# Loads and first projections of a local attention laid over the end of the stage before, and a third tensor read into three buffers

**Profiler page.** How to read it: one execution, slowest core, us unless ns; L and a number is a source line. 1 busy time by engine, 2 the same in 40 slices (tenths; PEclk the granted TensorE clock), 3 DMA queues, 4 the chain that set the end, 5 groups by cost and what they waited for, 6 DMA issues and landing times.

```text
span 5319.0 us, 107745 instructions; the slowest of 8 cores (5299.1 to 5319.0 us)
## 1 busy us (share of the span) xinstructions
PE 4742.9 (89%) x40928; PEld 2492.0 (47%) x41648; DVE 2146.2 (40%) x3152; ACT 2824.3 (53%) x3385; POOL 1528.2 (29%) x1510
## 2 busy tenths in 40 slices
PE   6999999999999996698969999996899879999997
PEld 3555555555555553355534444442455534444443
DVE  1122222222223122577743333331677734566554
ACT  3999999999999994355521111110455511111111
POOL 0000000000000000566653222220666755556652
PEclk9999999999999998799979999998899989999998
DMA  6001010001000011322293112214122492333333
GB/s 112 2 10 33 10 33 10 33 10 41 6 29 26 9 33 52 68 80 66 84 185 76 48 50 65 64 44 100 32 81 81 109 176 64 96 108 107 112 109 99
DMA packets 203446, 339.65 MB, mean 64 GB/s; under 512 B 23148, under 2 KB 69228, under 8 KB 201920
## 3 DMA queue, kind: packets, MB, share of 16 engines
q1 hardware_dynamic: 118496, 223.60, 13.4%
q0 software_dynamic: 66016, 75.56, 9.7%
q10 hardware_dynamic: 18432, 33.56, 2.2%
HBM read 309.65 MB, written 98.57 MB: 77 GB/s over the span
## 4 chain that ended last, share of the span: by engine, by line
PE 51%; ACT 24%; issue 7%; DVE 7%; DMA 5%; POOL 3%; POOLq 1%; ACTq 1%; another core or an unknown queue 0%; DVEq 0%; SPq 0%
ACT P L476 23%; PE PS L1275 22%; PE PS L1291 7%; PE PS L616 5%; PE PS L266 3%; PE PS L289 3%; PE PS L304 2%; PE PS L709 2%; POOLq L185 1%; PE PS L668 1%; PE PS L641 1%; DVE XC L1181 1%; DMA XA<-xA 1%; PE PS L698 1%; PE PS L730 1%
## 5 line engine op out<-in xcount | busy, mean ns | idle before, releaser
L476 ACT ACTIVATE P<-PS 128x1024 bf16<-128x1024 f32 x2048 | 1906.1, 1075 | 61.2 <-PE PS L289 56.1
L1275 PE MATMUL PS<-H2B,W1S 128*128 128x512 bf16 x5395 | 1191.1, 380 | 32.9 <-POOLq L185 26.2
L304 PE MATMUL PS<-VVT,P 128*128 128x65 bf16 x16384 | 828.1, 194 | 89.4 <-issue 58.6
L304 PEld LDWEIGHTS PS<-VVT,P 128*128 128x128 bf16 x16384 | 771.5, 98 | 276.5 <-issue 32.3
L1275 PEld LDWEIGHTS PS<-H2B,W1S 128*128 128x128 bf16 x5504 | 539.1, 98 | 679.5 <-issue 32.7
L289 PE MATMUL PS<-QV,KV 64*128 64x512 bf16 x4096 | 805.9, 385 | 21.4 <-ACT P L476 17.4
L1386 ACT ACTIVATE GTMP<-PS,B1G 128x512 f32<-128x512 f32 (+1 forms) x352 | 241.9, 687 | 928.2 <-PE PS L1275 886.3
L1291 PE MATMUL PS<-ACTB,W2S 128*128 128x512 bf16 x2759 | 610.5, 379 | 37.6 <-DVE R L1328 34.6
L1318 DVE SCALAR_TENSOR_TENSOR ACTB<-PS,B1A,GTMP 128x512 bf16<-128x512 f32 (+1 forms) x352 | 263.6, 749 | 785.9 <-PE PS L1275 755.4
L965 ACT ACTIVATE PX<-PS 128x1024 bf16<-128x1024 f32 (+3 forms) x312 | 309.5, 992 | 335.7 <-PE PS L709 313.3
L616 PE MATMUL PS<-WQKV,HT 128*128 128x512 bf16 x1454 | 352.9, 388 | 120.9 <-POOL HT L1061 107.5
(11 more groups left out here) (149 smaller groups left out, 5262.4 us busy)
## 6 DMA issues: line engine op xcount, KB each, us to landing
W1S<-w POOLq DMA_DIRECT2D x20, 1024.0 KB, 51.7
RT<-xT SPq DMA_DIRECT2D x8, 2048.0 KB, 10.7
xA<-RT SPq DMA_DIRECT2D x64, 256.0 KB, 2.1
XRW<-xA SPq DMA_DIRECT2D x8, 2048.0 KB, 8.9
xB<-XRW SPq DMA_DIRECT2D x64, 256.0 KB, 2.8
R<-xB SPq DMA_DIRECT2D x64, 256.0 KB, 3.9
xC<-R SPq DMA_DIRECT2D x64, 256.0 KB, 2.4
XRW<-xC SPq DMA_DIRECT2D x8, 2048.0 KB, 9.0
```

The lines of the kernel that those rows point to most:

```text
L304: m = pe.matmul(PS[:, ab + qs * 65:ab + qs * 65 + 65], P4[kc % 4][:, g * 512 + qs * 128:g * 512 + qs * 128 + 128], VVT[p % 2][:, g * 2080 ...
L476: a.activation(P4[B % 4][:], PS[:, c0:c0 + 1024], AF.Exp, scale=1.0 / 1024.0).then_inc(p_exp, 1)
L1275: m = pe.matmul(PS[:, b:b + 512], W1S[:, wa:wa + 128], H2B[:, mc * 512:mc * 512 + 512], start=(mc == 0), stop=(mc == 7))
```

**Old kernel.**

| what | value |
|---|---|
| time, median of 3 executions | 5316.87 us (5315.49 to 5684.35) |
| profiled execution, its own time | 5320.57 us |
| its span, slowest core (all cores 5299.1 to 5319.0) | 5319.0 us |
| granted TensorE clock, mean of the span on each core | 0.959 to 0.964 |
| TensorE matmul busy | 4742.9 us (89%) |
| ScalarE, VectorE, GpSimd busy | 2824.3, 2146.2, 1528.2 us |
| L476, exponential 128x1024 of the first attention | x2048, mean 1075 ns |
| L289, its scores (TensorE) | x4096, busy 805.9 us |
| L304, its product with the values (TensorE) | x16384, busy 828.1 us |
| ScalarE activations in the window of rows 3 | 43 |
| L1291, down matmuls of both MLPs | x2759 recorded, busy 610.5 us |
| L616, q, k, v projections of both local attentions | x1454 recorded, busy 352.9 us |
| TensorE before L616, waiting for the zeroed column of HT (POOL L1061), two waits | 107.5 us |

**Reference program.**

```python
x = layernorm(x + attention(x))            # 16 heads of 64, over a raw reshape of the projections
y = x                                      # 8 x 4096 x 1024, float32
for l in (0, 1):
    h = shift_token(y)                     # the upper 512 channels come from the token before
    q, k, v = split(h @ wqkv[l], 3)        # 8 heads of 64
    q, k = l2norm(q) * q_scale[l], l2norm(k) * k_scale[l]
    q, k = rotary_xpos(q, k)               # tables of cos, sin and a position-dependent scale
    y = y + local_attention(q, k, v) @ wo[l]      # windows of 512, looking one window back
    h = layernorm(shift_token(y)) * ln_g[l] + ln_b[l]
    a, g = split(h @ w1[l] + b1[l], 2)     # 2 x 2730
    y = y + (a * gelu(g)) @ w2[l] + b2[l]
out = layernorm(x + y)
```

**Modification.**

- The loads of the local attention's weights, first two windows and tables (`"load"`, `"tables"`) are issued in the last pass of the first attention for the first local attention, and once the last chunk's up steps are done for the second.
- For the second local attention the first eight projection units (k and q of the first window, `"lead"`), their norms and the rotation of the keys (`"keys"`) also move ahead of the fence: TensorE does the units between the down tiles 4 and 5 of the last chunk of the first MLP. The first local attention runs them after its fence, as before.
- The rotary tables get memory of their own, below offset 122176 of the region, and the first attention's buffers are laid out anew, so that the last pass uses nothing that the loads write over.
- The matmuls without use are left out of the last pass of the first attention.
- In the second MLP XA is read into three buffers, XA and the two GELU buffers GTMP, which lie unused during the down tiles; ScalarE waits for them before the next chunk's first two GELUs.

The new memory layout and the repeated changes of signatures are left out of the diff.

```diff
                 kind, i = us[f // 8]
                 if kind == "no":
-                    idle_mm(p, qb, i, f % 8)
+                    if p < 7:
+                        idle_mm(p, qb, i, f % 8)
                 else:
...
             load_x(q)
+        g.wait_ge(fl_mm, place("vt", 7, 7) + 1)
+        g.wait_ge(x1_out, 16 * 8 * 2)
+        f1_pool(g, 0, xS["xA"], xS["xB"], "load")
     def s1_sp(s):
...
             s.dma_start(RT[:].rearrange("p (m t) -> p m t", t=512),
                         col3(xT_h, 512 * q, 512 * q + 512)).then_inc(xr_in, 16)
+            if q == 7:
+                s.wait_ge(fl_ev, place("qk", 7, 15) + 1)
+                s.wait_ge(s_mm, 256 * 7)
+                f1_sp(s, 0, xS["xA"], xS["xB"], "tables")
             for mc in range(8):
...
             m.then_inc(f_pv, 1)
-        for u in lead_units(l):
+        if part == "lead":
+            for u in lead_units(l)[:8]:
+                unit(u)
+            return
+        for u in lead_units(l)[8:]:
             unit(u)
...
             v.tensor_tensor(r, PS[:, UB[bank]:UB[bank] + 512], r, ALU.add).then_inc(f_res, 1)
+        W0 = 8 * l
+        if part == "tables":
+            v.wait_ge(tb_in, 16 * 6 * (l + 1))
+            tables(T1K, T2K, TRW[2], TRW[3], KSC, 1.0)
+            tables(T1Q, T2Q, TRW[0], TRW[1], QSC, 8.0)
+            return
+        if part == "norms":
+            for which in (0, 1):
+                for tt in range(4):
+                    square_sum(W0, which, tt)
+                inverse_norm(W0, which)
+            return
         for i in range(3):
...
             v.memset(MXC[i][:], NEG).then_inc(mx_none, 1)
         v.wait_ge(mx_none, 2 * l + 2)
-        v.wait_ge(tb_in, 16 * 6 * (l + 1))
-        tables(T1K, T2K, TRW[2], TRW[3], KSC, 1.0)
-        W0 = 8 * l
-        for tt in range(4):
-            square_sum(W0, 0, tt)
-        tables(T1Q, T2Q, TRW[0], TRW[1], QSC, 8.0)
-        inverse_norm(W0, 0)
-        for tt in range(4):
-            square_sum(W0, 1, tt)
-        inverse_norm(W0, 1)
         for which in (0, 1):
...
                          AF.Exp).then_inc(f_exp, 1)
-        for n, u in enumerate(lead_units(l)):
+        if part == "lead":
+            for n, u in enumerate(lead_units(l)[:8]):
+                drain(u)
+                if n == 4:
+                    norm(8 * l, 0)
+            norm(8 * l, 1)
+            return
+        for u in lead_units(l)[8:]:
             drain(u)
-            if n == 4:
-                norm(8 * l, 0)
-            if n == 8:
-                norm(8 * l, 1)
         for W in range(8 * l, 8 * l + 8):
...
             m.then_inc(sel, 1)
-        g.dma_start(WQKV[:].rearrange("p (m c) -> p m c", c=1536),
-                    ffn_h[l]["wqkv"].rearrange("(m p) c -> p m c", p=128)).then_inc(wqkv_in, 16)
-        load_h(8 * l)
-        load_h(8 * l + 1)
-        g.wait_ge(ht_in[0], 32 * (4 * l + 1))
-        g.memset(HT[0][:].rearrange("p (m t) -> p m t", t=512)[:, 4:8, 0:1], 0.0).then_inc(ht0, 1)
+        if part == "load":
+            g.dma_start(WQKV[:].rearrange("p (m c) -> p m c", c=1536),
+                        ffn_h[l]["wqkv"].rearrange("(m p) c -> p m c", p=128)).then_inc(wqkv_in, 16)
+            load_h(8 * l)
+            load_h(8 * l + 1)
+            g.wait_ge(ht_in[0], 32 * (4 * l + 1))
+            g.memset(HT[0][:].rearrange("p (m t) -> p m t", t=512)[:, 4:8, 0:1],
+                     0.0).then_inc(ht0, 1)
+            return
+        if part == "keys":
+            for r in range(8):
+                rotate(8 * l, 0, r // 4, r % 4)
+            return
         g.dma_start(WOF[:].rearrange("p (m c) -> p m c", c=1024),
                     ffn_h[l]["wof"].rearrange("(m p) c -> p m c", p=128)).then_inc(wof_in, 16)
-        for which in (0, 1):
-            for r in range(8):
-                rotate(8 * l, which, r // 4, r % 4)
+        for r in range(8):
+            rotate(8 * l, 1, r // 4, r % 4)
         kb = (0, 1, 2, 3, 4, 5, 5, 6)
...
                         halves(g, "ln", 8 * l)
-    def f1_sp(s, l, x_in, x_out):
+    def f1_sp(s, l, x_in, x_out, part):
         f = ffn_h[l]
-        for t, h in ((TRW[2], tab_h["ci"]), (TRW[3], tab_h["si"]), (KSC, f["ksrep"]),
-                     (TRW[0], tab_h["cs"]), (TRW[1], tab_h["ss"]), (QSC, f["qsrep"])):
-            s.dma_start(t[:], h).then_inc(tb_in, 16)
+        if part == "tables":
+            for t, h in ((TRW[2], tab_h["ci"]), (TRW[3], tab_h["si"]), (KSC, f["ksrep"]),
+                         (TRW[0], tab_h["cs"]), (TRW[1], tab_h["ss"]), (QSC, f["qsrep"])):
+                s.dma_start(t[:], h).then_inc(tb_in, 16)
+            return
         for w in range(8):
...
     def rows(j):
         return 128 if j < 20 else 106 if j == 20 else 64
+    def xa_place(C, ct):
+        b = (0, 1, 2, 0, 1, 2, 1, 0)[ct]
+        return (XA, GTMP[0], GTMP[1])[b], a_in[b], 16 * ((3, 3, 2)[b] * (C - 8) + (1, 1, 1, 2, 2, 2, 3, 3)[ct])
...
             for ct in range(8):
                 down(C, ct)
+                if C == 7 and ct == 4:
+                    f1_pe(pe, 1, None, None, "lead")
         if l == 1:
...
                                    ALU.add, ALU.add).then_inc(x3_res, 1)
             if l == 1:
-                v.wait_ge(a_in, 16 * (k - 63))
+                xa, landed, count = xa_place(C, ct)
+                v.wait_ge(landed, count)
                 v.wait_ge(x3_res, k + 1)
                 y = r[:] if C < 15 else YF[:, 512 * ct:512 * ct + 512]
-                v.tensor_tensor(y, r[:], XA[:], ALU.add).then_inc(y_add, 1)
+                v.tensor_tensor(y, r[:], xa[:], ALU.add).then_inc(y_add, 1)
...
                 if C == 15:
                     last_apply(14, ct)
+                if C == 7 and ct == 2:
+                    f1_dve(v, 1, None, None, "tables")
+                if C == 7 and ct == 4:
+                    f1_dve(v, 1, None, None, "norms")
         if l == 1:
...
                 if C > 0 or j >= 2:
                     a.wait_ge(act_ok, 22 * C + j - 1)
+                if C > 8 and j < 2:
+                    a.wait_ge(y_add, 8 * (C - 9) + (7, 6)[j])
...
             if c < 7:
                 rstd(a, "ln", C + 1)
+        if l == 0:
+            f1_act(a, 1, None, None, "lead")
         if l == 1:
...
                     sum_tile(g, kind, q, i)
                 halves(g, kind, q)
+        if l == 0:
+            g.wait_ge(w1_mm, 43 * 8)
+            for k in (13, 14, 15):
+                g.wait_ge(r_out[k % 3], 16 * (k // 3 + 1))
+            f1_pool(g, 1, xS["xC"], xS["xD"], "load")
+            f1_pool(g, 1, xS["xC"], xS["xD"], "keys")
...
         def load_a(C, ct):
-            k, c = 8 * C + ct, C % 8
-            if k >= 65:
-                s.wait_ge(y_add, k - 64)
-            s.dma_start(XA[:], xS["xA"][ct * 128:ct * 128 + 128,
-                                        512 * c:512 * c + 512]).then_inc(a_in, 16)
+            c = C % 8
+            xa, landed, count = xa_place(C, ct)
+            if ct == 0 and C > 8:
+                s.wait_ge(y_add, 8 * (C - 8))
+            elif ct in (1, 2):
+                s.wait_ge(act_ok, 22 * (C + 1))
+            elif ct > 2:
+                s.wait_ge(y_add, 8 * (C - 8) + (0, 1, 2, 4, 3)[ct - 3] + 1)
+            s.dma_start(xa[:], xS["xA"][ct * 128:ct * 128 + 128,
+                                        512 * c:512 * c + 512]).then_inc(landed, 16)
...
                 load_y(14, 0)
                 load_y(14, 1)
+            if l == 1:
+                load_a(C, 1)
+                load_a(C, 2)
+            if C == 7:
+                s.wait_ge(w1_mm, 43 * 8)
+                f1_sp(s, 1, xS["xC"], xS["xD"], "tables")
             for ct in range(8):
-                if l == 1 and ct < 7:
-                    load_a(C, ct + 1)
+                if l == 1 and ct < 5:
+                    load_a(C, (3, 4, 5, 7, 6)[ct])
                 if C < 15:
...
             fence(g, 1)
             for l in (0, 1):
-                f1_pool(g, l, *x4[2 * l])
+                if l == 0:
+                    f1_pool(g, l, *x4[2 * l], "keys")
+                f1_pool(g, l, *x4[2 * l], "main")
                 fence(g, 2 * l + 2)
```

More of the change, by code:

```diff
@@ L85, in build_nc @@
     WV = nxt("WV", (128, 8 * D), BF16)
+    XPT = [nxt(f"XPT{i}", (128, 4096), BF16) for i in (0, 1)]
+    QV = [nxt("QV0", (128, 4096), BF16)]
+    KV = [nxt("KV0", (128, 4096), BF16)]
+    VVT = [nxt("VVT0", (128, 2 * 2080), BF16)]
+    UNS = [nxt("UNS0", (128, 4096), BF16)]
+    BQR = nxt("BQR", (128, D), F32)
+    BKR = nxt("BKR", (128, D), F32)
+    EARLY = 122176
+    assert cur[0] <= R0 + EARLY
+    cur[0] = R0 + EARLY
     WOA = nxt("WOA", (128, 8 * D), BF16)
[L87 to L90, removed]
+    QV.append(nxt("QV1", (128, 4096), BF16))
+    KV.append(nxt("KV1", (128, 4096), BF16))
+    VVT.append(nxt("VVT1", (128, 2 * 2080), BF16))
     P4 = [nxt(f"P{i}", (128, 1024), BF16) for i in range(4)]
     ATOK = [nxt(f"ATOK{i}", (128, 512), BF16) for i in (0, 1)]
```

(41 more changed lines are left out.)

**Effect.** The kernel now needs 1.4% less time.

| what | before | after |
|---|---|---|
| time, median | 5317.1 us | 5246.6 us (5245.2 to 5248.0, 4 runs) |
| ratio of the two | | 0.9859, 95% interval 0.9838 to 0.9880 |
| spans of the cores in the profiled execution | 5299.1 to 5319.0 us | 5228.4 to 5243.5 us |
| granted TensorE clock, by core | 0.959 to 0.964 | 0.966 to 0.970 |

The kernel is 1.4% faster, some 71 us; the sum had said 98 us.

A forecast was written before the change was run, and what follows sets the result against it. The prediction took loads to bound the kernel at both stage ends around a local attention, with TensorE standing still. Gains of 44 + 26 + 28 = 98 us gave 5219 us, stated as 5222, range 5203 to 5262 us.

The forecast's parts named there:

- First end: First local attention's start: loads move into the first attention's last pass, projections start right after the fence; 44 us gained.
- Second end: First MLP's end into second local attention: loads and first projections run among the last down tiles; 26 us gained.
- Second MLP: Down tiles: TensorE waits 34.6 us for VectorE, which waits 49.3 us for XA; reading two ahead gains 28 us.
- The rival, a falling clock in the last pass: First attention's last pass: without useless matmuls TensorE's clock halves, up to 170 us, about 5390 us; slower by over 2%: 0.03.
- The 3 us kept back: Forecast 5222 us instead of the sum's 5219, since GpSimd and VectorE would run beside each other more.

**Why the prediction was right in its range and wrong in one term.**

The forecast was 5222 us, from a sum of 44 + 26 + 28 us, with a range of 5203 to 5262 us; 5246.6 us was measured. The range held by its width: one of the three terms was missing almost whole, and the range reached 40 us above the forecast where the miss was 25. The main cause of the gain is that two stretches in which TensorE stood still for loads were filled: the loads of the first local attention now run beside the first attention's last pass, and those of the second, with its first projections, beside the first MLP's last chunk. With the first put back alone the kernel took 46 us more (one execution, no interval), with the second put back alone 22 us more (ratio to the kernel before 0.9901 instead of 0.9859, with intervals that just touch; 19 to 29 us by its stages). The third part of the change, the second MLP's three buffers for XA (the second tensor that is added to each output tile), gave 4 to 5 us on the mean of the eight cores.

- **First end, loads gone from the start of the first local attention, 44 us said: right.** TensorE's 42.5 us on the load of the first window are gone; it starts 0.5 us after the fence. The stage became 41 to 47 us shorter.
- **Second end, loads and first projections under the first MLP's last tiles, 26 us said: right in size.** Measured 19 to 28 us by stages. Only 18 us of idle TensorE were counted on, and there were 24: the window's load took 46.7 us instead of the 42 counted, and a residual's load went out behind 4 MB of tables and landed after 31.5 us instead of about 4. The Trainium skill, "DMA: Bandwidth & Descriptors", section "Queues, rings and completion order", says that on each DMA engine the descriptors of a hardware queue's ring are consumed in order. The trace agrees: the residual behind the tables took 31.5 us, the next one, with the tables done and the other queue's loads still running, 8.5 us. The late residual cost little, since TensorE had to wait for the window anyway.
- **Second MLP, 28 us said for reading XA ahead into three buffers: wrong, 3 to 7 us.** The step that failed was to read a wait of TensorE for VectorE and a wait of VectorE for XA as one chain. They lay in different tiles. TensorE stops before tiles 5 and 6 of a chunk, for the residuals of tiles 3 and 4, and between the residuals of tiles 0 and 5 VectorE has no idle time at all: residual, addition and a quarter of the next chunk's layer norm take it 7.4 us in each of tiles 1 to 3 against TensorE's 4.75 us. The waits for XA, 49 us, begin at tile 5, when VectorE has caught up. With the three buffers alone the kernel took 0.9987 of the time before (0.9962 to 1.0013), and TensorE's wait was 22.8 us on core 3 and 22.8 to 34.6 us over the eight cores, both as before. With the quarters of the norm behind tiles 0, 1, 3 and 5 instead of 0 to 3, and nothing else, TensorE's wait fell from 28.5 to 4.1 us on core 3 and the kernel took 26 us less. With GpSimd's sums beside those quarters cut to 8 of 512 columns, a tile took VectorE 5.0 us, TensorE did not stop, and the second MLP took 36 to 40 us less: the quarters are slow because GpSimd works beside them.
- **Where the buffers' gain went.** With the norm behind tiles 0 to 3 they removed one limit and met another right behind it: VectorE's wait for XA, 49.2 us, went, and its wait for the residual's loads rose from 7.5 to 30.4 us. With the norm spread they are worth 20 to 23 us, since the waits for XA then fall between VectorE's pieces of norm. In the second MLP the buffers alone give 6 to 7 us, the spread alone 11 to 14, both 33 to 35: the two gains are not additive, and the prediction had booked most of the joint gain to one of them.
- **Not in the sum: a few us in the first attention.** The stage was 2 to 7 us shorter, and 5 to 9 us longer again with the first end undone. These are near the spread of the stage itself: in the profiles of four kernels that share the change at the first end its mean over the cores is 2099.7 to 2102.8 us, in three that have it as before 2103.4 to 2105.7 us. The last exponential started at 2050.4 to 2053.6 us on the eight cores instead of 2053.2 to 2058.2, so the difference is there before the stage's tail. What gives it was not separated.
- **The rival, a falling clock in the last pass, up to 170 us: did not occur.** Without the useless matmuls TensorE was 81% busy in the 40 us looked at instead of 96 to 99%, and the granted clock was 1.00; over some 216 us of the pass it was 0.97 to 0.98 instead of 0.99, and ScalarE was done with its last exponentials no later than before.
- **The 3 us kept back for GpSimd and VectorE running beside each other more:** no run isolates them. Where their meeting costs much, in the second MLP, it did so before the change.

**What to carry to other kernels.**

A wait of A for B and a wait of B for a load are one chain only if they lie at the same place in the loop: look at the timeline of B over one iteration before booking the load's wait as A's gain. If B shows no idle time where A stops, its work or its order is the limit, and a buffer buys little until that is moved (here 5 us, and 20 to 23 once it was). Loads of the next stage are cheap to hide beside a stage that another engine paces, but on a shared queue they hold up small loads that the running stage still needs.

**What the runs showed of the hardware.**

VectorE's pieces of layer norm take longer while GpSimd works on its sums: 544 ns (median) for the 128x512 scale and shift in the first MLP, where GpSimd is idle in the down tiles, and 1300 ns in the second; the 128x1024 product 1225 and 1875 ns. With GpSimd's sums cut they fall to means of 603 and 1273 ns. The first subtraction of each quarter is 1218 ns in the kernels before and after; it begins just before GpSimd's square (4467.86 against 4468.15 us in the chunk shown above), and there it is the square that stretches, to 1.83 us from the 1.04 us that it takes beside a residual (at 4490.30 us). With the norm spread the order turns round behind tiles 3 and 5: GpSimd's addition begins first (4476.42 against 4476.93 us), and the subtraction takes 2.28 us. The Trainium skill, "SBUF — State Buffer", section "Who interferes with whom", names both forms: "A DVE instruction with two SBUF inputs contends with a GpSimd instruction that reads SBUF", and VectorE's scalar operations do so in their two-port modes, whichever starts first keeping the ports for its whole instruction. The trace agrees: VectorE's later pieces stretch by 0.65 and 0.76 us, where VectorE began first GpSimd's piece stretches by 0.79 us, and where GpSimd began first VectorE's subtraction stretches by 1.06 us. Which mode the scale and shift ran in no run here shows.

The loads of 3 MB of weights, two windows and 4 MB of tables beside the attention's last pass left its pace as it was: in the 20 us from 1820 us, with the DMA engines busy all the time (153 GB/s), ScalarE did 23 exponentials, as before the change with the engines 1% busy, and in the 40 us from 1940 us, with the tables under way (197 GB/s), 44 instead of 45.

Short stops of TensorE can cost clock as well as time. In the second MLP, after a stop of 2.47 us, the granted clock in the next 4 us was 0.57 in some chunks (22 matmuls took 6.59 us) and 1.00 in others (4.91 us). It showed only in the wait table, where the next stop was shorter by as much.
